# Reordering the end of a two-layer transformer tower on one Trainium2 core

## The chip, the cores and the metric

The kernel runs on one core of one Trainium2 (trn2) chip. The metric is the device time of one execution in microseconds (us): the median of the runs. The profiled execution is one run of its own; its span reaches from its first to its last recorded instruction.

## The reference

64 images of 64x64x3 become 1024 tokens (16 patches each) of width D = 256. Then, in float32:

```
h = patches @ W.T + b + pos_emb
h = h + attn0(layernorm(h))            # 16 heads of 64, causal
h = h + fp8_ffn(layernorm(h))          # relu, hidden 1024, fp8-rounded hidden and w2
h = h + attn1(layernorm(h))            # the same shape, with ALiBi
x = layernorm(h)
s = max(|x|, 1e-12)/127 per token;  r = max|rhs|/127 per column
h = h + (round(x/s) @ round(rhs/r)) * s * r
```

Attention is within one image of 16 tokens, so scores stand in blocks of 16 (kept in windows of 32 keys). Layer norm has no gain or bias. 1/std comes from (var + eps) to the power -0.5 on GpSimd.

## The kernel before

Tokens are cut into 8 tiles of 128, the tiles into two halves of four. `h` is [128, 8, 256] in SBUF. One attention of one half is a pass: passes 0 and 1 are layer 0, passes 2 and 3 are layer 1; the feed-forward part lies between passes 1 and 2. Weights and activations of the projections are split into a high and a low float32r part, and every product has three terms (high-high, high-low, low-high).

Each engine has its own written-out program (`@block.tensor` and so on), so all orders are by hand. Engines meet only at semaphores. TensorE (PE) writes into two rings of PSUM: four "A" banks (`uses_of_a`, L66) emptied by ScalarE (ACT), and two "D" slots of two banks each (`uses_of_d`, L107) emptied by VectorE (DVE). A use of a ring waits until the use that lies one ring length before it is emptied (`a_use` L434, `d_use` L443). The D ring has one pair of counters, `dve_full` and `dve_emptied`.

A pass has four units of four heads. Its work on each engine:

- PE (L645): eight `project_v` and eight pairs of `project_qk` (L475, six matmuls of 512 columns each), `scores` (L515) per unit into a D slot, `attend` (L533) per unit into two A banks, and the output projection `out_hi` (L553, L554) and `out_lo` (L562). The output of the four tiles lies in two D uses, `(p, "out", 0)` and `(p, "out", 1)`, one bank per tile.
- DVE (L1103): per unit `softmax_shift` (mask or ALiBi from PSUM L1123, row maximum, subtraction) and, after ACT's exponential, `softmax_finish` (row sum, scaling, four 32x32-block transposes L1157 into `pt`). At the pass's end it adds the projection to `h` (L1183), takes `bn_stats` (L937) and makes mean and variance by hand in six small instructions (L945 to L954).
- ACT (L823): evicts each A bank in the order of issue (q L770, k L775, v L784, attended values twice L801: full and rounded), with `exp(p, unit)` (L788) in between.
- GpSimd (POOL): low parts of attended values (`split_o` L385) and of transposed tokens (L356), the bias added to `h` (L392), `power` (L348).

PE works one pass ahead where it can: between `attend(p, 2)` and the last output projections, `fill` and `fill_more` issue q and k of pairs 0 and 1 of the next pass. In the next pass the order is v 0, `scores` of unit 0, v 1, and so on. DVE takes the scores of unit 0 only after the additions to `h`.

The end: `quantise_tokens(6, 0, ...)` (L968) for half 0 runs on DVE after the last softmax of pass 3; PE transposes the int8 values (held in bf16, L468) in `fill_more` of pass 3 and multiplies half 0 (`int8_product`, L608) after everything else. Half 1 is quantised in two tile pairs, the first partly on POOL (L368, L371, L374). Products lie in D slots; DVE scales all of them by row and column (L1003), POOL adds `h` for tiles 0 to 5 (L428), DVE for tiles 6 and 7 (L1246), and four DMAs of 256 KB (L323) write the result.

Of the kernel before, what the change touches and what calls it, by code (L numbers as in the profile page):

```python
# [31 lines left out]
P = 128  # L32
# [36 lines left out]
def uses_of_a():  # L69
# [6 lines left out]
    for p in range(PASSES):  # L76
# [5 lines left out]
        order += [(p, "v", 5), *qk(p, 6, 7), (p, "v", 6), (p, "o", 2), (p, "o", 3), (p, "v", 7)]  # L82
        if p < PASSES - 1:
            order += [("x", p, i) for i in range(HT)]
        order += [(p, "o", 4), (p, "o", 5)]
        if p == 1:
            order += [("f", 0, 0), ("f", 0, 1)]
        elif p < PASSES - 1:
            order += qk(p + 1, 0)
        else:  # L90
            order += [("rhs", 0), ("rhs", 1), ("scale", 0), ("scale", 1)]
        order += [(p, "o", 6), (p, "o", 7)]
# [6 lines left out]
        elif p < PASSES - 1:  # L99
            order += qk(p + 1, 1)  # L100
        else:
            order += [("int8", 0, i) for i in range(HT)]
    order += [("int8", 1, i) for i in range(HT)]
# [3 lines left out]
def uses_of_d():  # L107

    order = [("embed", s) for s in range(HALVES * D_OUT)]
    for p in range(PASSES):  # L110
        order += [(p, "s", unit) for unit in range(UNITS)]
        order += [(p, "out", s) for s in range(D_OUT)]
        if p == 1:
            order += [("down", half, s) for half in range(HALVES) for s in range(D_OUT)]
    order += [("product", half, s) for half in range(HALVES) for s in range(D_OUT)]
# [6 lines left out]
def build(nc, t):  # L122

    with ExitStack() as ctx:
# [31 lines left out]
        ones = sb("ones", [P, P])  # L156

# [30 lines left out]
        scaled = work[:, 6 * HALF:10 * HALF].rearrange("p (i d) -> p i d", i=TILES)  # L188
# [16 lines left out]
        y = ot[:, 0:4, :].rearrange("p k (i d) -> p (k i) d", d=D)  # L205
# [5 lines left out]
        halves = sb("halves", [P, 4, HT])  # L211
        idle = sb("idle", [P, 1])
        mean = sb("mean", [P, TILES])
# [10 lines left out]
        trec = sb("trec", [P, HT])  # L224

# [8 lines left out]
        dve_full = sem("dve_full")  # L234
        dve_emptied = sem("dve_emptied")
# [5 lines left out]
        xq_ready = sem("xq_ready")  # L241
        var_ready = sem("var_ready")
        rstd_ready = sem("rstd_ready")
        xt_lo = sem("xt_lo")
        o_even = sem("o_even")
        o_lo = sem("o_lo")
# [7 lines left out]
        trec_ready = sem("trec_ready")  # L254
        rounding = sem("rounding")
        y_ready = sem("y_ready")
# [48 lines left out]

        block = ctx.enter_context(nc.Block())

        @block.sync
        def _(sp):
            for name, dst, src in loads:  # L310
                if name == "wqkv1_0":
                    sp.wait_ge(dve_full, D_AT[1, "s", UNITS - 1] + 1)
                if name == "rT":
                    sp.wait_ge(dve_full, D_AT[1, "out", D_OUT - 1] + 1)
# [3 lines left out]
            for i in range(TILES // 2):  # L318
                if i < TILES // 2 - 1:
                    sp.wait_ge(y_ready, 2 * i + 2)  # L320
                else:
                    sp.wait_ge(y_last, 2)
                sp.dma_start(out[:, 2 * i:2 * i + 2, :], y[:, 2 * i:2 * i + 2, :]).then_inc(y_out, 16)  # L323
            sp.wait_ge(y_out, 16 * (TILES // 2))

        @block.gpsimd
        def _(pool):
# [7 lines left out]
            pool.memset(mhalf[:, :], -0.5).then_inc(consts, 1)  # L335

# [5 lines left out]
            pool.wait_ge(consts, 4)  # L342
# [20 lines left out]
            def quantise_tokens():  # L363

                x = xn[:, 0:2, :]
                pool.wait_ge(trec_ready, 1)
                for i in range(2):
                    pool.tensor_scalar(xn[:, i, :], xn[:, i, :], trec[:, i:i + 1], MAGIC, ALU.mult, ALU.add)\  # L368
                        .then_inc(rounding, 1)
                pool.wait_ge(rounding, 2)  # L370
                pool.tensor_scalar(x, x, MAGIC + INT8_MAX, MAGIC - INT8_MAX, ALU.min, ALU.max).then_inc(rounding, 1)  # L371
                power(8, 1, 2, HT)
                pool.wait_ge(rounding, 3)
                pool.tensor_scalar(xq[:, 0:2, :], x, MAGIC, None, ALU.subtract).then_inc(rounding, 1)  # L374

            def attention(p, normalised):
# [27 lines left out]
                split_o(6)  # L404
                split_o(7)
# [17 lines left out]
            quantise_tokens()  # L423

            for i in range(0, TILES - 2, 2):
                pool.wait_ge(dve_emptied, D_AT["product", i // HT, i % HT // 2] + 1)
                for e in range(2):
                    pool.tensor_tensor(y[:, i + e, :], scaled[:, i + e, :], h[:, i + e, :], ALU.add)\  # L428
                        .then_inc(y_ready, 1)
        @block.tensor  # L430
        def _(pe):
# [11 lines left out]
            def d_use(key):  # L443
# [4 lines left out]
                if n >= D_RING:  # L448
                    pe.wait_ge(dve_emptied, n + 1 - D_RING)
                return dslot[n % D_RING]  # L450
# [51 lines left out]
            def scores(p, unit):  # L502

                pe.wait_ge(act_emptied, A[p, "k", 2 * unit + 1] + 1)
                slot = d_use((p, "s", unit))
# [11 lines left out]
                mm.then_inc(dve_full, 1)  # L517

            def attend(p, unit):
# [4 lines left out]
                out = [a_use((p, "o", 2 * unit + c)) for c in range(2)]  # L524
                for j in range(2):
                    pair = 2 * unit + j
                    for i in range(HT):
# [8 lines left out]
                mm.then_inc(act_full, 2)  # L536

            slots = {}

            def out_hi(p, pairs, tiles=range(HT)):  # L540
# [3 lines left out]
                for i in tiles:  # L544
                    if pairs[0] == 0:
                        if i == 0:
                            pe.wait_ge(wo_lo_ready, 2 * layer + 2)
                        if i % 2 == 0:
                            slots[i // 2] = d_use((p, "out", i // 2))
                    out = slots[i // 2][:, i % 2, 0:D]  # L550
# [760 lines left out]
```

## Time and profile before

| | us |
|---|---|
| median of 3 runs | 315.37 (315.07 to 316.15) |
| profiled execution, its own time | 315.15 |
| its span | 313.4 |
| PE busy | 288.8 (92%) |
| DVE busy | 229.0 (73%) |
| ACT busy | 156.8 (50%) |
| POOL busy | 90.3 (29%) |

Busy times are sums over instructions of one engine; the shares are of the span and say nothing of which engine waits for which. The mean granted TensorE clock is 0.971 of full speed. The chain that ended last is 58% PE and 26% DVE.

### The profile page before, as it was taken

How to read it: one execution, taken by the hardware profiler on the slowest of the kernel's cores; microseconds unless marked ns; L12 is line 12 of the kernel's file. 1: busy time of each engine (PE TensorE's matmuls, PEld its weight loads, DVE VectorE, ACT ScalarE, POOL GpSimd, SP SyncE). 2: the span in 40 equal slices, each digit the busy share in tenths (PEclk: the TensorE clock that was granted, in tenths of full speed). 3: DMA queues.
4: the chain of work that ended last, by engine and by line, in shares of the span. 5: the costliest groups of instructions: out<-in, count | busy, mean ns of one | idle time of the engine just before them, and what ended most of it. 6: DMA issues, size and time to landing. Idle time of an engine off the chain costs nothing.

```text
span 313.4 us, 7807 instructions
## 1 busy us (share of the span) xinstructions
PE 288.8 (92%) x3364; PEld 239.6 (76%) x3364; DVE 229.0 (73%) x456; ACT 156.8 (50%) x270; POOL 90.3 (29%) x99
## 2 busy tenths in 40 slices
PE   8999999998999999999998999999999999988522
PEld 7778778888888788979886777788988778777401
DVE  0069699998449978952687998697807669789495
ACT  1037784773724376563868334568462446724300
POOL 3010510324515020633340450034353103303463
PEclk9999999999999999999999999999999999997955
DMA  6999400000000000400930000000000000000003
GB/s 189 291 391 411 150 3 2 2 3 0 4 0 2 2 2 3 135 4 0 311 127 0 1 2 3 0 2 2 2 2 2 2 0 2 2 3 2 0 0 134
DMA packets 9265, 17.19 MB, mean 55 GB/s; under 512 B 1424, under 2 KB 6928, under 8 KB 8720
## 3 DMA queue, kind: packets, MB, share of 16 engines
q1 hardware_dynamic: 9232, 16.71, 15.2%
q8 instruction: 26, 0.43, 0.6%
q14 instruction: 7, 0.06, 0.1%
HBM read 15.66 MB, written 1.05 MB: 53 GB/s over the span
## 4 chain that ended last, share of the span: by engine, by line
PE 58%; DVE 26%; ACT 4%; DMA 3%; issue 3%; SPq 3%; POOL 1%; DVEq 0%; ACTq 0%
PE banks L475 38%; DVE pt L1157 6%; DVE work L1123 5%; PE banks L533 4%; PE dslot L515 4%; PE dslot L553 4%; PE dslot L554 3%; DMA work<-wqkv_dram 3%; PE dslot L562 3%; SPq L315 3%; DVE work L1147 2%; DVE wqkv L1013 2%; DVE rowsum L1142 1%; POOL xt L356 1%; DVE work L1131 1%
## 5 line engine op out<-in xcount | busy, mean ns | idle before, releaser
L475 PE MATMUL banks<-xt,wqkv 128*128 128x512 f32 x384 | 93.2, 396 | 0.7 <-POOL xt L356 0.6
L475 PEld LDWEIGHTS banks<-xt,wqkv 128*128 128x128 f32 x384 | 71.5, 188 | 18.5 <-POOL xt L356 0.9
L475 PE MATMUL banks<-wqkv,xt 128*128 128x512 f32 x192 | 51.5, 404 | 0.0
L1157 DVE STREAM_TRANSPOSE pt<-work 32x512 f32<-32x512 f32 x64 | 45.0, 703 | 1.2
L385 POOL TENSOR_TENSOR ot_lo<-ot_full,ot_hi 128x512 fp32r<-128x512 f32 x16 | 20.3, 1287 | 74.1 <-ACT ot_hi L801 74.1
L475 PEld LDWEIGHTS banks<-wqkv,xt 128*128 128x128 f32 x192 | 34.8, 188 | 8.1
L385 POOL TENSOR_TENSOR ot_lo<-early,ot_hi 128x512 fp32r<-128x512 f32 x16 | 20.2, 1286 | 65.8 <-ACT ot_hi L801 65.8
L554 PE MATMUL dslot<-wo_lo,ot_hi 128*128 128x256 f32 x128 | 31.9, 285 | 0.0
L784 ACT ACTIVATE work<-banks 128x512 f32<-128x512 f32 x24 | 14.2, 597 | 29.0 <-PE banks L475 26.5
L1183 DVE TENSOR_TENSOR h<-dslot,h 128x256 f32<-128x256 f32 x16 | 6.0, 415 | 29.7 <-PE dslot L562 29.7
L348 POOL TENSOR_TENSOR rstd<-veps,mhalf 128x4 f32<-128x4 f32 (+1 forms) x9 | 9.5, 1056 | 53.5 <-DVE veps L954 53.5
L554 PEld LDWEIGHTS dslot<-wo_lo,ot_hi 128*128 128x128 f32 x128 | 24.7, 193 | 0.1
L1123 DVE TENSOR_TENSOR work<-dslot,keep 32x512 f32<-32x512 f32 x32 | 22.0, 687 | 2.7 <-PE dslot L515 1.7
L1142 DVE TENSOR_REDUCE rowsum<-work 128x16 f32<-128x512 f32 x16 | 11.0, 685 | 17.0 <-ACT work L788 17.0
L475 PE MATMUL banks<-xt,w 128*128 128x512 f32 x96 | 23.2, 397 | 0.0
L1123 DVE TENSOR_TENSOR work<-dslot,alibi 32x512 f32<-32x512 f32 x32 | 22.0, 687 | 1.0
L801 ACT ACTIVATE ot_hi<-banks,bqkv 128x512 fp32r<-128x512 f32 x32 | 22.0, 689 | 0.0
L475 PEld LDWEIGHTS banks<-xt,w 128*128 128x128 f32 x96 | 17.7, 187 | 4.2
L356 POOL TENSOR_TENSOR xt<-xt_full,xt 128x256 fp32r<-128x256 f32 x20 | 15.5, 804 | 10.7 <-ACT xt L753 10.7
L770 ACT ACTIVATE work<-banks,bq 128x512 f32<-128x512 f32 x16 | 11.1, 693 | 14.8 <-PE banks L475 14.8
L533 PEld LDWEIGHTS banks<-pt,work 64*64 64x64 f32 x768 | 13.9, 138 | 5.7 <-issue 3.5
L788 ACT ACTIVATE work<-work 128x512 f32<-128x512 f32 x16 | 10.0, 626 | 15.3 <-DVE work L1136 15.3
(118 smaller groups left out, 511.1 us busy)
## 6 DMA issues: line engine op xcount, KB each, us to landing
work<-wqkv_dram SPq DMA_DIRECT2D x6, 512.0 KB, 10.3
early<-wqkv_dram SPq DMA_DIRECT2D x6, 512.0 KB, 5.7
ot<-w_dram SPq DMA_DIRECT2D x2, 1024.0 KB, 13.4
early<-patches_dram SPq DMA_DIRECT2D x2, 768.0 KB, 8.6
wo<-wo_dram SPq DMA_DIRECT2D x1, 1024.0 KB, 13.5
early<-wo_dram SPq DMA_DIRECT2D x1, 1024.0 KB, 9.2
out_dram<-ot SPq DMA_DIRECT2D x4, 256.0 KB, 2.2
early<-tok_w_dram SPq DMA_DIRECT2D x6, 128.0 KB, 2.8
```

Of the source, the lines that this page charges most:

```text
L356: pool.tensor_tensor(xt[:, LO, :, cols], xt_full[:, :, cols], xt[:, HI, :, cols].bitcast(F32), ALU.subtract).then_inc(xt_lo, 1)
L385: pool.tensor_tensor(ot_lo[layer][:, pair, :], ot_full[layer][:, pair, :], ot_hi[:, pair, :].bitcast(F32), ALU.subtract).then_inc(o_lo, 1)
L475: mm = pe.matmul(out, lhsT(a, k), rhs(b, k), start=((k, a, b) == terms[0]), stop=((k, a, b) == terms[-1]))
L515: mm = pe.matmul(slot[rows, e, at:at + HP], qt[pair % 4][dims, cols], kt[pair % 4][dims, cols], start=True, stop=True)
L533: mm = pe.matmul(out[c][e * DH:(e + 1) * DH, at:at + HP], v[pair // 4 * HT + i][rows, head * DH:(head + 1) * DH], pt[rows, unit % 2, (e * ...
L553: pe.matmul(out, ot_hi[:, k, cols], wo_hi[layer][k], start=(k == 0), stop=False)
L554: pe.matmul(out, ot_hi[:, k, cols], wo_lo[layer][:, k, :], start=False, stop=False)
L784: act.activation(v[n], filled((p, "v", n))[:, :], ACT.Copy).then_inc(act_emptied, 1)
L801: ins = act.activation(dst[:, pair + j, :].rearrange("p (i c k) -> p i c k", c=2, k=HP), src, ACT.Identity, bias=bqkv[layer][:, 2 * PAIRS ...
L1123: ins = dve.tensor_tensor(dst, src, m, ALU.mult if layer == 0 else ALU.add)
L1142: step(dve.tensor_reduce(rowsum[:, :], s, AX.X, ALU.add))
L1157: last = dve.transpose(pt[rows, q % 2, :, near], S[rows, q % 2, :, :])
```

## The change

1. **D slots.** Each slot gets its own pair of semaphores (`slot_full[i]`, `slot_emptied[i]`). The output of a pass is one D use `(p, "out")` of four tiles in two banks, tiles 0 and 1 in the first bank. Each bank is opened by a matmul with `start=True` over its 512 columns: in passes 0 to 2 the bf16 identity times a column of zeros, in pass 3 the float32 identity times `h`, so that in pass 3 the bank holds h + projection and DVE's addition goes away. `out_first` tells that the first bank is full.
2. **Scores ahead.** For p = 0 and 2, `fill_more` is q and k of pair 1 and then `scores(p + 1, 0)`, and stands ahead of `out_hi(p, (4, 5))`. DVE does `softmax_shift(p + 1, 0)` before the additions to `h`; ACT does `exp(p + 1, 0)` first in the next pass.
3. **Exponentials.** From pass 1 on, `exp(p, 1)` and `exp(p, 2)` stand ahead of the evictions of q and k of pairs 5 and 7, and in pass 2 `exp(p, 0)` ahead of q 3.
4. **Statistics.** Mean and variance come from `bn_aggr` per tile and one addition of eps.
5. **End, half 0.** ACT centres the tokens (`centre(6, ...)`, four instructions) in pass 3 after v 1; DVE makes the factors (`factors(6, ...)`: an absolute maximum over four tiles and seven small instructions) between `softmax_shift(3, 1)` and `softmax_finish(3, 1)`; POOL quantises (four multiplications, two clampings, two subtractions) after `split_o(1)`. PE runs `turn_rhs` and `turn_quantised` after v 6, ahead of `attend(3, 1)`, and both int8 products after v 7. Products lie in A banks; ACT scales them by row, POOL by column and adds `h` (`finish`), ahead of `split_o(4)`. `attend(3, 2)` stands ahead of the output projection.
6. **End, half 1.** The last unit's attended values come in two groups of one pair each (`apart`); ACT rounds them (`round_o`) and DVE makes the low part straight from PSUM (`split_last`, two instructions a pair). Statistics read PSUM. ACT centres and keeps `h` (`keep_h`), DVE makes factors and quantises both tile pairs, PE transposes and multiplies pair by pair, ACT scales tiles 4 and 5 by row and POOL finishes them; DVE scales and adds tiles 6 and 7, each written by its own DMA of 128 KB.

```diff
@@ PE, attention(p) @@
-                    scores(p, 0)
+                    if p == HALVES:
+                        scores(p, 0)
...
                 project_v(p, 6)
+                if p == PASSES - 1:
+                    turn_rhs()
+                    turn_quantised()
                 attend(p, 1)
                 scores(p, 3)
                 project_v(p, 7)
                 if p < PASSES - 1:
                     turn(p, normalised)
+                else:
+                    int8_product(0, 0)
+                    int8_product(0, 1)
+                    attend(p, 2)
                 for tiles in ((0, 1), (2, 3)):
                     out_hi(p, range(4), tiles)
                     out_lo(p, range(4), tiles)
-                attend(p, 2)
-                fill()
                 if p < PASSES - 1:
+                    attend(p, 2)
+                    fill()
                     attend(p, 3)
+                    fill_more()
                     out_hi(p, (4, 5))
                     out_lo(p, (4, 5))
-                    fill_more()
@@ PE @@
+            def open_bank(p, bank, i):
+                if p < PASSES - 1:
+                    pe.matmul(bank, identb[:, :], zeros[:, 0:1].broadcast_to([P, 2 * D]), start=True, stop=False)
+                else:
+                    pe.wait_ge(h_biased, PASSES)
+                    pe.matmul(bank, ident[:, :], h[:, HT + i:HT + i + 2, :].rearrange("p i d -> p (i d)"),
+                              start=True, stop=False)
...
+            def next_scores(p):
+                project_qk(p, 1)
+                scores(p, 0)
...
+            for s in range(D_OUT):
+                pe.wait_ge(xq_ready, D_OUT + s + 1)
+                int8_transpose(1, 2 * s)
+                int8_transpose(1, 2 * s + 1)
+                int8_product(1, s)
@@ ACT, attention(p) @@
+                if p % HALVES == 1:
+                    exp(p, 0)
                 empty_v(p, 0)
                 empty_v(p, 1)
+                if p == PASSES - 1:
+                    centre(6, 0, 0, HT)
...
-                empty_qk(p, 6, 7)
-                exp(p, 2)
+                empty_qk(p, 6)
+                if p > 0:
+                    exp(p, 2)
+                empty_qk(p, 7)
...
                 empty_v(p, 6)
+                if p == PASSES - 1:
+                    empty_rhs()
+                    empty_int8(0)
                 empty_o(p, 1)
@@ POOL, attention(p) @@
                 split_o(1)
+                if p == PASSES - 1:
+                    quantise_tokens()
                 split_o(2)
                 split_o(3)
                 if p < PASSES - 1:
                     split_all(p)
+                else:
+                    pool.wait_ge(act_emptied, A["scale", KD - 1] + 1)
+                    finish(0)
+                    finish(2)
@@ DVE, attention(p) @@
+                if half == 0:
+                    softmax_shift(p, 0)
+                    normalise(norm, 1)
+                    softmax_finish(p, 0)
+                else:
+                    softmax_finish(p, 0)
+                    if p < PASSES - 1:
+                        normalise(norm, 0)
...
                 if p == PASSES - 1:
-                    quantise_tokens(6, 0, 0, HT)
+                    split_last(6)
+                    split_last(7)
+                    ... bn_stats from PSUM, statistics, per tile pair
+                    return
+                if half == 0:
+                    softmax_shift(p + 1, 0)
...
             attention(3)
-            dve.wait_ge(act_emptied, A["scale", KD - 1] + 1)
-            int8_scale(0, 0)
-            quantise_tokens(8, 1, HT // 2, HT)
-            int8_scale(0, 1)
-            int8_scale(1, 0)
-            int8_scale(1, 1)
+            factors(7, 1, 0, 2)
+            quantise_tokens(2, 0, 2)
+            factors(8, 1, 2, HT)
+            quantise_tokens(3, 2, HT)
```

## Rows read from the trace of the kernel before

**Rows 1.** Windows: stretch, length, busy time (count) per engine, clock, DMA share, GB/s.
```profile
270.00:285.00 15.00, 11.97 (x222) 10.74 (x215) 13.82 (x21) 7.12 (x14) 5.09 (x4) 1.00 0.01 3
285.00:300.00 15.00, 9.80 (x121) 8.43 (x120) 10.04 (x33) 3.51 (x8) 4.31 (x6) 0.84 0.00 1
300.00:313.40 13.40, 3.37 (x19) 1.71 (x16) 9.44 (x26) 1.32 (x4) 6.88 (x9) 0.50 0.23 78
```
**Rows 2.** Waits of PE over the whole span: total us, times, longest.
```profile
PE dslot L608 <- DVE h L1183: 4.1, 1, 4.1
PE banks L468 <- POOL w2q L374: 3.0, 1, 3.0
...
PE banks L597 <- ACT ot_hi L801: 2.3, 1, 2.3
PE dslot L553 <- DVE work L1123: 1.5, 2, 0.8
...
PE banks L533 <- DVE pt L1157: 0.8, 2, 0.6
```
**Rows 3.** Windows around the place where the clock falls in pass 3.
```profile
281.00:284.90 3.90, 1.63 (x16) 1.46 (x15) 3.83 (x6) 3.47 (x8) 2.52 (x2) 1.00 0.00 0
284.90:288.30 3.40, 3.40 (x63) 3.18 (x65) 3.26 (x10) 0.00 (x0) 0.03 (x1) 0.50 0.02 5
```
**Rows 4.** Timeline, end of pass 2: start, us, engine, line, work.
```profile
228.14 0.69 ACT L775 ACTIVATE work<-banks,bqkv 128x512 f32<-128x512 f32 x1
231.05 0.70 ACT L801 ACTIVATE ot_hi<-banks,bqkv 128x512 fp32r<-128x512 f32 x1
237.70 1.56 PE L475 MATMUL banks<-wqkv,xt 128*128 128x512 f32 x6
239.19 1.16 PE L515 MATMUL dslot<-work 64*64 64x64 f32 x64
```
**Rows 5.** Price of matmuls: timeline of the embedding, chain of waits in pass 3.
```profile
25.36 2.76 PE L635 MATMUL dslot<-early 128*128 128x256 f32 x12
250.04 8.59 PE banks L475 x36
```
**Rows 6.** Timeline of pass 3 before its end, PE and DVE.
```profile
269.18 1.16 PE L533 MATMUL banks<-pt,work 64*64 64x64 f32 x64
273.74 2.84 DVE L1123 TENSOR_TENSOR work<-dslot,alibi 32x512 f32<-32x512 f32 x4
280.46 2.85 DVE L1157 STREAM_TRANSPOSE pt<-work 32x512 f32<-32x512 f32 x4
...
292.74 0.73 PE L562 MATMUL dslot<-wo_hi,ot_lo 128*128 128x256 f32 x4
```
**Rows 7.** Timeline: the quantisation's pieces on ACT and POOL.
```profile
291.13 1.22 ACT L759 ACTIVATE early<-banks 128x256 bf16<-128x256 bf16 x4
298.81 0.94 POOL L368 TENSOR_SCALAR xn<-xn,trec 128x256 f32<-128x256 f32 x2 [2.10 <-DVE trec L985]
299.85 0.61 POOL L371 TENSOR_SCALAR xn<-xn 128x512 f32<-128x512 f32 x1
301.85 1.54 POOL L374 TENSOR_SCALAR w2q<-xn 128x512 bf16<-128x512 f32 x1
```
**Rows 8.** Timeline of the last 20 us, DVE and POOL.
```profile
293.58 0.76 DVE L1183 TENSOR_TENSOR h<-dslot,h 128x256 f32<-128x256 f32 x2 [3.54 <-PE dslot L562]
296.00 0.71 POOL L348 TENSOR_TENSOR rstd<-veps,mhalf 128x2 f32<-128x2 f32 x1 [3.32 <-DVE veps L954]
301.97 0.96 DVE L977 TENSOR_SCALAR xn<-h,mean,rstd 128x256 f32<-128x256 f32 x2
305.68 0.43 DVE L995 TENSOR_SCALAR w2q<-xn 128x512 bf16<-128x512 f32 x1
307.67 1.73 DVE L1003 SCALAR_TENSOR_TENSOR work<-dslot,tscale,rsb 128x256 f32<-128x256 f32 x4 [0.78 <-PE dslot L608]
309.43 1.22 DVE L1246 TENSOR_TENSOR ot<-work,h 128x256 f32<-128x256 f32 x2
```

More of the change, by code:

```diff
@@ L100, in uses_of_a @@
             order += qk(p + 1, 1)
-        else:
-            order += [("int8", 0, i) for i in range(HT)]
-    order += [("int8", 1, i) for i in range(HT)]
+    for s in range(D_OUT):
+        order += [("int8", 1, 2 * s), ("int8", 1, 2 * s + 1), ("product", 1, s)]
     return {key: n for n, key in enumerate(order)}
@@ L111, in uses_of_d @@
         order += [(p, "s", unit) for unit in range(UNITS)]
-        order += [(p, "out", s) for s in range(D_OUT)]
+        order += [(p, "out")]
         if p == 1:
             order += [("down", half, s) for half in range(HALVES) for s in range(D_OUT)]
-    order += [("product", half, s) for half in range(HALVES) for s in range(D_OUT)]
     return {key: n for n, key in enumerate(order)}
@@ L422, in _ @@
             power(7, 1, 0, 2)
[L423 to L429, printed above, removed]
+            power(8, 1, 2, HT)
+            finish(HT)
         @block.tensor
@@ L504, in scores @@
                 pe.wait_ge(act_emptied, A[p, "k", 2 * unit + 1] + 1)
-                slot = d_use((p, "s", unit))
+                slot, full = d_use((p, "s", unit))
                 for j in range(2):
@@ L523, in attend @@
                 pe.wait_ge(pt_ready, p * UNITS + unit + 1)
-                out = [a_use((p, "o", 2 * unit + c)) for c in range(2)]
+                apart = p == PASSES - 1 and unit == UNITS - 1
+                if not apart:
+                    out = [a_use((p, "o", 2 * unit + c)) for c in range(2)]
                 for j in range(2):
                     pair = 2 * unit + j
+                    if apart:
+                        out = [a_use((p, "o", pair)), a_use((p, "o", pair, "b"))]
                     for i in range(HT):
@@ L579, in down @@
                     pe.wait_ge(act_emptied, A["f", half, KH - 1] + 1)
-                slot = d_use(("down", half, s))
+                slot, full = d_use(("down", half, s))
                 for e in range(2):
@@ L753, in empty_turn, with empty_int8 @@
                     act.activation(xt[:, HI, :, cols], src, ACT.Copy).then_inc(act_emptied, 1)
-            def empty_int8(half):
-                for i in range(HT):
+            def empty_int8(half, first=0, last=HT):
+                for i in range(first, last):
                     src = filled(("int8", half, i))[:, 0:D // 2].bitcast(BF16).rearrange("p (k n) -> p k n", k=KD)
@@ L1174, in attention @@
+                softmax_finish(p, 3)
                 if p == PASSES - 1:
-                    quantise_tokens(6, 0, 0, HT)
+                    split_last(6)
+                    split_last(7)
+                    n = D_AT[p, "out"]
+                    for s in range(D_OUT):
+                        if s == 0:
+                            dve.wait_ge(out_first, p + 1)
+                        else:
+                            dve.wait_ge(slot_full[n % D_RING], n // D_RING + 1)
+                        for i in (2 * s, 2 * s + 1):
+                            step(dve.bn_stats(stats[:, i, :], out_of(dslot[n % D_RING], i)))
+                        statistics(half, 2 * s, 2 * s + 2)
+                    return
```

501 lines of the change are left out of this document (298 added, 203 removed).

## The prediction, made before the changed kernel ran

> **What bounds the kernel now.** I read the windows by stage first, then PE's waits, then the timeline of the last two passes. Up to 270 us PE is the limit: the long waits of [rows 2] (4.1, 3.0 and 2.3 us, and half of the 1.5 us) belong to the end, and in the passes only 0.8 us (L553, for the D slot of the fourth unit's scores, pass 0) and 0.8 us (L533, for `pt`: 0.2 in pass 0, 0.6 in pass 1) are lost. So in passes 0 to 2 the time is PE's own work, and anything added to PE there is paid in full. From 270 us on PE is no longer full: busy 11.97 of 15, 9.80 of 15, then 3.37 of 13.4 us, while DVE is busy 13.82, 10.04 and 9.44 [rows 1]. There a serial chain over DVE, POOL, ACT and PE sets the end: DVE sees the first output tiles at 293.58 [rows 8] and the span ends 19.8 us later.
>
> **Passes 0 to 2.** All positions below are in the profiled execution's time (span 313.4, own time 315.15, so 1.75 us lie outside the span).
>
> Opening a bank costs PE 512 columns. A single-pass matmul of 512 columns goes by every 8.59/36 = 0.239 us [rows 5]. The zeros have a bf16 identity as weights, so I take this row's price: 2 x 0.24 = 0.47 us per pass. It can hardly be below half of it or above the float32 price below (0.9 us), so 0.2 to 1.8 us per pass are the ends; I stay at the nearest row.
>
> Scores ahead: the 1.09 us of PE (1.16 in [rows 4] with the pipeline's end) are moved, not removed. But `scores(p+1, 0)` now stands directly behind the k projection that it reads. In pass 2, ACT's four evictions of `attend(2, 3)`, 0.58 apart, the last from 231.05, put its end near 229.2; q and k of pair 1 then take 2 x 6 x 0.239 = 2.8 us, to 232.0. ACT is free of them at 231.65, then evicts q (0.6 to the next start) and k (0.69), to 232.9 [rows 4]. PE stands 0.95 us. Before, out_hi(4, 5) and out_lo(4, 5) lay there and hid this. Same in pass 0: twice 0.95. Between 0 (ACT keeps up) and 1.4 (all three evictions late).
>
> Gained: the output no longer takes the D slot of the fourth unit's scores, so the 0.8 us of L553 in pass 0 goes; DVE starts the second half with one shift done, so L533's 0.2 and 0.6 us should go. The exponentials ahead of evictions bring DVE 1 to 2 us earlier per unit, but DVE is not awaited in these passes; ACT may now stand for a shift with evictions behind it. The k of pair 6 is out about when the shift is done, so it stands some 0.1 to 0.3 us while PE has four banks: I cost it at 0. `bn_aggr` and the eps addition replace six small instructions and are hidden behind PE too.
>
> Sum at the start of pass 3's first v: pass 0: +0.47 + 0.95 - 0.8 - 0.2 = +0.4; pass 1: +0.47 - 0.6 = -0.1; pass 2: +0.47 + 0.95 = +1.4. In all +1.7, and 1.09 of scores are already done: 237.86 + 2.8 = 240.65.
>
> **Pass 3.** Before, 237.86 to 269.18 are 31.3 us, of them 1.09 scores [rows 4, 6]. So v 6 is issued at 240.65 + 30.25 = 270.9. There `turn_rhs` and `turn_quantised` now stand. POOL: `attend(3, 0)` ends at 261.4, its eviction and two split_o bring POOL to 265.2; then 4 x 0.47 + 2 x 0.61 + 2 x 1.54 = 6.2 us [rows 7] to 271.4. This is not the last to come: the A ring is. ACT must evict v 6 (to 271.6), two rhs banks, two scale banks and two int8 banks (0.3 each, 1.22/4, [rows 7]) before `attend(3, 1)` gets its second bank, at 273.4. PE works 1.1 us of these 2.5 and stands 1.4.
> Then: attend and scores 2.0 to 275.4; v 7 1.4; eight bf16 matmuls of 256 columns 0.9, to 277.7; attend(3, 2) 1.1, to 278.8; first output part. An output tile pair over pairs 0 to 3 is 24 matmuls of 256 columns, half of 0.239 us each: 2.87. In front of each a float32 opening of 512 columns: 12 records of 256 columns take 2.76 - 0.2, 0.22 each, and a float32 matmul of 256 columns is two records [rows 5], so 0.87. Together 7.5, to 286.25. Out_hi(4, 5) 1.9, to 288.1. DVE: the fourth unit took 273.74 to 283.31, 9.6 us [rows 6]; now from 275.5 to 285.1. So PE, not `pt`, is late, with 2.9 us of slack for DVE. attend(3, 3) to 289.15, out_lo(4, 5) to 290.1, out_hi(6, 7) to 291.05. `split_last` starts when ACT has rounded pair 6 (289.45): four reads of PSUM at 0.43 (1.73/4, [rows 8]) end at 291.2, PE stands 0.2. DVE sees the first tiles 0.84 after out_lo's start (292.74 against 293.58 before, [rows 6, 8]): 292.15, and the next pair 1.4 later. That is 1.4 us earlier than before, although 1.7 came later into the pass.
>
> **The end.** DVE: second pair's stats and moments 293.55 + 0.75 + 0.5 = 294.8 (the first pair's, ACT's centring and POOL's 0.71 us power [rows 8] lie beside it). Factors and quantising of a pair: before, 301.97 to 306.11 = 4.15 us [rows 8] with normalising (about 1.0) in it; now 3.15. Two pairs: 301.1. From the last subtraction's end (306.11) to the scaling of the last product before is at most 309.43 - 0.87 - 306.11 = 2.45 us [rows 8]; I take 2.3: 303.4. Scaling 0.87, additions 1.0 (1.22 before, beside POOL [rows 8]): 305.3. After the last addition before came 313.4 - 310.65 = 2.75: end at 308.0. The saving here: half 0's product, scaling and addition (6 of 8 scaling instructions on DVE's tail) are gone, and only tiles 6 and 7 are behind the last product. 308.0 is 5.4 us under 313.4: 315.15 - 5.4 = 309.75 in its own terms, or 309.9 against the median of 315.37, which is 0.2 higher. I forecast 309.8.
>
> **POOL beside DVE.** In [rows 7] the same 512 elements took 0.61 us on POOL at L371 and 1.54 at L374, and during the latter DVE ran the two of L977 in 0.96 [rows 8]. The Trainium skill, "SBUF — State Buffer", section "Who interferes with whom", has a rule for it: VectorE and GpSimd share a port pair by an exclusive lock, and a VectorE instruction with two SBUF inputs waits out a GpSimd instruction that reads SBUF, and the other way round. By that rule moving quantisation and `finish` (12 us of POOL) beside the softmax holds DVE in its two subtractions and scalings per unit; the slack of 2.9 us would be mostly used, and the sum would stay.
>
> **Rivals.**
> 1. The clock falls in pass 3. Before, PE was busy 1.63 of 3.9 us and then ran 3.4 us at 0.50, which is 1.2 of 2.4 GHz [rows 3]. Now it is busy 1.1 of 2.5 us at 271 to 273.4, so the same can happen there: half of 3.4 us is lost, 1.7, giving 311.5. Against it: the low stretch is shorter and dense work lies on both sides. 20%.
> 2. The end is less short than I sum it. It is a chain of some 30 dependent steps on four engines; if the new ones (three small steps in the factors, ACT between product and POOL, DMA by tile) cost 0.1 us more each, or the last pair is held by the evictions in front of it, it gives 312.3. 10%.
> 3. Slower: PE waits in `turn_quantised` for POOL, with `attend(3, 1)`, `scores(3, 3)` and the whole rest behind it. If all its POOL instructions go at 2.5 times their price, as L374 against L371, the 6.2 us become 15.5: ready at 280.8 instead of 272.6, +8.2, and the clock falls too (+1.7): 319.7. It is slower than before from 5.6 us late on. For it: eight instructions beside a busy DVE. Against it: the 1.54 is in my sum already, and much of DVE's work then is PSUM reads and transposes. 5%.
> 4. The move ahead doesn't do what it says, and the boundary waits don't come either (ACT is earlier than I think): 308.2. 10%.
>
> **How the numbers follow.** My forecast holds 55%, with its own range 308.6 to 311.0. The range from 307.8 to 312.8 takes in rivals 1, 2 and 4 nearly whole. A measurement here can tell 0.3% (0.9 us) from no change. Faster by more: 0.90; within: 0.03; slower: 0.07.
>
> **What would show it.** Right: PE's waits for `scores(1, 0)` and `scores(3, 0)` of about 1 us each, for ACT's k; v of pass 3 starting 2.8 us later than 237.86; a PE low stretch at 271 to 273.4 ended by ACT's evictions and no wait for POOL in L468 there; DVE's first statistics from PSUM near 292.2; DVE's last addition ending near 305.3. Wrong: DVE or `pt` being awaited at `attend(3, 3)`, a clock of 0.5 ahead of 290, or a last stretch after the first output tiles longer than 17 us instead of 15.8.

## The result and the profile after

The changed kernel takes 307.54 us (median of 4 runs, 306.96 to 307.83), the kernel before 315.76 us in the same comparison (4 runs, 315.07 to 316.26): a ratio of 0.9739, 95% interval 0.9712 to 0.9765. It is faster by 8.2 us, where 5.6 were forecast. The time lies 0.26 us below the range of 307.8 to 312.8. The profiled execution took 307.42 us, with a span of 305.3 and a mean granted clock of 0.985 (before: 315.15, 313.4, 0.971).

The windows of the changed kernel, columns as in [rows 1]; the busy times stand in the order PE, PEld (PE's weight loads), DVE, ACT, POOL:

```profile
270.00:285.00 15.00, 14.77 (x274) 12.49 (x273) 9.40 (x14) 9.04 (x21) 11.88 (x13) 1.00 0.12 38
285.00:300.00 15.00, 8.62 (x119) 7.01 (x117) 9.60 (x34) 6.09 (x16) 2.91 (x5) 0.88 0.00 0
300.00:305.30 5.30, 1.01 (x4) 0.44 (x4) 1.63 (x4) 0.10 (x1) 1.58 (x3) 0.50 0.30 99
```

Against [rows 1]: from 270 to 285 us PE went from 11.97 to 14.77 us busy of 15, and the last window is 5.3 us long instead of 13.4. Behind 285 us DVE is busy 11.23 us in all, where it was 19.48. The work of half 0 has left the tail, and POOL carries it inside pass 3 (5.09 became 11.88).

PE's waits over the span of the changed kernel (total us, times, longest):

```profile
PE banks L506 <- DVE w2q L1137: 5.3, 2, 4.4
PE dslot L553 <- ACT work L841: 1.6, 2, 0.8
PE banks L666 <- ACT early L825: 1.4, 2, 0.7
PE banks L575 <- DVE pt L1301: 1.2, 1, 1.2
```

Gone are the waits of [rows 2] for `h` (4.1), for POOL's quantised tokens (3.0) and for ACT's attended values (2.3). What is left of the end is one chain: L506 waits for DVE to quantise the last two tile pairs. The second row is the price of the scores ahead: L553 waits twice 0.8 us for ACT's k. The last row, 1.2 us for `pt` in pass 0, was 0.2 before.

Pass 3 and the end in the changed kernel's timeline (start, duration, engine, line, shapes, count, idle time before and who ended it):

```profile
263.44 2.29 POOL L385 TENSOR_SCALAR xn<-xn,factor 128x256 f32<-128x256 f32 x4
265.82 1.32 POOL L390 TENSOR_SCALAR xn<-xn 128x512 f32<-128x512 f32 x2
267.22 3.38 POOL L394 TENSOR_SCALAR w2q<-xn 128x512 bf16<-128x512 f32 x2
268.71 0.40 PE L653 MATMUL banks<-identb,rhs 128*128 128x128 bf16 x4
270.66 0.40 PE L506 MATMUL banks<-identb,w2q 128*128 128x128 bf16 x4 [0.19 <-ACT early L825]
271.09 1.16 PE L575 MATMUL banks<-pt,work 64*64 64x64 f32 x64
...
290.23 0.76 DVE L1337 BATCH_NORM_STATS2 stats<-dslot 128x6 f32<-128x256 f32 x2 [0.84 <-PE dslot L621]
298.53 0.43 DVE L1137 TENSOR_SCALAR w2q<-xn 128x512 bf16<-128x512 f32 x1
301.38 0.87 DVE L1410 SCALAR_TENSOR_TENSOR early<-banks,tscale,rsb 128x256 f32<-128x256 f32 x2 [2.42 <-PE banks L666]
302.29 0.76 DVE L1416 TENSOR_TENSOR early<-early,h 128x256 f32<-128x256 f32 x2
```

`turn_rhs` starts at 268.71 and `attend(3, 1)` at 271.09: 2.4 us. POOL's three groups end at 270.60, so the last int8 transposes could not have gone sooner even with a free bank. DVE sees the first output tiles at 290.23; the end comes 15.1 us later (19.8 before).

To compare kernels I count positions from the start of the first `scores(0, 0)`. That point lies between 37.46 and 39.18 us from the span's start in the 17 profiled executions here. The landing of the patches has a part in it: PE's wait for that DMA (`early<-patches_dram`) is 0.4 us in the changed kernel and 1.5 in an experiment below whose scores start at 38.85. It is not the whole of it, since another waits 1.6 and starts at 38.11. With one profiled execution of each kernel it is not shown whether the beginning differs from kernel to kernel or from run to run. From there on two kernels with the same code up to a point agree within a few hundredths (`scores(1, 0)` at 48.79 to 48.82 in eight of them), and the kernel before and the same kernel with its tiles moved by 64 bytes, which differ in nothing else, agree to 0.10 at `scores(3, 1)` and 0.09 at the end. In us:

| from the first scores | before | forecast | after | after, tiles where they were |
|---|---|---|---|---|
| `scores(1, 1)` | 64.73 | 65.15 | 65.45 | 65.55 |
| `scores(2, 0)` | 145.19 | 145.48 | 144.87 | 145.59 |
| `scores(3, 1)` | 210.67 | 212.37 | 210.95 | 212.23 |
| DVE's first read of the output | 255.37 | 253.94 | 252.51 | 253.96 |
| end of the span | 275.19 | 269.79 | 267.58 | 269.05 |

The forecast column is the prediction's sum less 38.21, the position of the first scores in the trace that it was made from (`scores(3, 1)` by it at 240.65 + 11.02 - 1.09 = 250.58, where 11.02 are before's 237.86 to 248.88). DVE's first read of the output is the addition L1183 before and the statistics of L1337 after. The last column is the experiment on placement.

### The profile page after: what moved, and what is told of

It is laid out like the page before. It is cut to its first block, busy times and chain, and to the rows that moved or that the text cites. A ratio compares the mean times of both kernels' runs of the same rounds, so it can differ in the third digit from the quotient of the medians.

```text
span 305.3 us, 7845 instructions
## 1 busy us (share of the span) xinstructions
PE 287.3 (94%) x3371; PEld 239.8 (79%) x3374; DVE 220.8 (72%) x436; ACT 161.7 (53%) x286; POOL 98.1 (32%) x108
## 4 chain that ended last, share of the span: by engine, by line
PE 70%; DVE 17%; ACT 6%; issue 2%; SPq 2%; DMA 1%; POOL 1%; DVEq 0%; ACTq 0%
PE banks L513 40%; PE banks L575 5%; PE dslot L609 5%; PE dslot L621 4%; PE dslot L553 4%; PE dslot L610 4%; DVE pt L1301 4%; DVE work L1267 4%; PE dslot L693 3%; PE dslot L682 2%; SPq L332 2%; DMA early<-patches_dram 1%; POOL xt L374 1%; PE dslot L643 1%; PE banks L494 1%
## 5 line engine op out<-in xcount | busy, mean ns | idle before, releaser
L513 PE MATMUL banks<-xt,wqkv 128*128 128x512 f32 x384 | 92.0, 394 | 0.7 <-POOL xt L374 0.6
L420 POOL TENSOR_TENSOR ot_lo<-ot_full,ot_hi 128x512 fp32r<-128x512 f32 x14 | 17.9, 1300 | 53.5 <-ACT ot_hi L867 53.5
L610 PE MATMUL dslot<-wo_lo,ot_hi 128*128 128x256 f32 x128 | 30.6, 279 | 0.0
L867 ACT ACTIVATE ot_hi<-banks,bqkv 128x512 fp32r<-128x512 f32 x30 | 20.7, 688 | 0.0
L374 POOL TENSOR_TENSOR xt<-xt_full,xt 128x256 fp32r<-128x256 f32 x20 | 16.9, 876 | 10.7 <-ACT xt L819 10.7
L575 PE MATMUL banks<-pt,work 64*64 64x64 f32 x768 | 16.3, 222 | 1.2 <-DVE pt L1301 1.2
L609 PE MATMUL dslot<-wo_hi,ot_hi 128*128 128x256 f32 x64 | 16.7, 301 | 0.0
L889 ACT ACTIVATE work<-banks,b 128x512 fp8e4<-128x512 f32 x16 | 10.8, 689 | 10.6 <-PE banks L513 10.6
```

Source lines behind the costliest of these rows:

```text
L374: pool.tensor_tensor(xt[:, LO, :, cols], xt_full[:, :, cols], xt[:, HI, :, cols].bitcast(F32), ALU.subtract).then_inc(xt_lo, 1)
L420: pool.tensor_tensor(ot_lo[layer][:, pair, :], ot_full[layer][:, pair, :], ot_hi[:, pair, :].bitcast(F32), ALU.subtract).then_inc(o_lo, 1)
L513: mm = pe.matmul(out, lhsT(a, k), rhs(b, k), start=((k, a, b) == terms[0]), stop=((k, a, b) == terms[-1]))
L575: mm = pe.matmul(out[c][e * DH:(e + 1) * DH, at:at + HP], v[pair // 4 * HT + i][rows, head * DH:(head + 1) * DH], pt[rows, unit % 2, (e * ...
L609: pe.matmul(out, ot_hi[:, k, cols], wo_hi[layer][k], start=False, stop=False)
L610: pe.matmul(out, ot_hi[:, k, cols], wo_lo[layer][:, k, :], start=False, stop=False)
```

## The experiments

**Where the tiles lie.** A row that the prediction did not weigh: the change declares a tile `zeros` of 4 bytes behind `ones`, and the kernel's `sb` counts tiles from multiples of 32 bytes, so `rhs`, `h`, `xn`, `xt`, `work` and what follows lie 32 bytes further. By the declared sizes several of them lay 32 bytes off a multiple of 64 before. The first experiment gives the kernel before a 4-byte tile that nothing uses:

```
         ones = sb("ones", [P, P])
+        spare = sb("spare", [P, 2], BF16)
```

> The kernel before with one unused tile of 4 bytes per partition put in after the tile ones, where the changed kernel has its zeros: everything allocated later in SBUF lies a little further on, nothing else changes. In the traces so far 36 matmuls of 512 columns take 8.59 us in the kernel before and with bn_aggr alone, and 8.51 us in the changed kernel and in all that have its slots. If the place in SBUF does it: 8.51 here, 1.5 us less over the kernel, 313.6 against 315. Rival: the slot counters or opened banks do it; then 8.59 and no change.

Measured: 314.79 us, ratio 0.9987 (0.9971 to 1.0004). The 1.5 us expected did not come: in time alone it is not told from no change. In the trace it is: `scores(3, 1)` at 209.89 instead of 210.67, the end at 274.29 instead of 275.19, 0.9 us. The reverse, the changed kernel with `zeros` declared last:

```
-        zeros = sb("zeros", [P, 2], BF16)      # behind ones
...
         factor = sb("factor", [P, HT])
+        zeros = sb("zeros", [P, 2], BF16)
```

> The changed kernel with its 4-byte tile zeros declared last, so that rhs, h, xn, xt and work lie where they lay before (by the declared sizes 32 bytes off a multiple of 64; every tile starts at a multiple of 32). If the place decides: 36 matmuls of 512 columns take 8.59 us again, and counted from the first scores the last pass's scores(3, 1) come at 211.7 instead of 210.95, the end 0.9 us later: 268.5. Rival: another part of the change makes them faster; then 8.51 and 267.6.

Measured: 309.60 us, ratio 0.9828 (0.9808 to 0.9847), apart from the 0.9739 (0.9712 to 0.9765) of the changed kernel. In the trace `scores(3, 1)` comes at 212.23 and the end at 269.05, both later than expected. Its span is 2.6 us longer than the changed kernel's (307.9, 305.3): 1.1 of that lies ahead of the first scores (38.85, 37.72) and is not shown to be the placement's, 1.47 behind them. And the kernel before with 64 bytes instead of 32:

```
         ones = sb("ones", [P, P])
+        spare = [sb(f"spare{i}", [P, 8]) for i in range(2)]
```

> The kernel before with two unused tiles of 32 bytes after ones: a shift of 64 bytes. If it is the remainder to 64 bytes that decides, as e10 (a shift of 32) against before suggests: 8.59 us for 36 matmuls, as without a shift. Rival: any shift does it; then 8.51.

Measured: 315.14 us, ratio 1.0004 (0.9987 to 1.0022). The row that tells them apart is the chain of waits, a piece of 36 matmuls of 512 columns on PE (start, length, what). The changed kernel:

```profile
249.83 8.51 PE banks L513 x36
```

The kernel before with 32 bytes more:

```profile
184.13 8.51 PE banks L476 x36
```

The changed kernel with `zeros` last:

```profile
185.60 8.59 PE banks L513 x36
```

The kernel before with 64 bytes more:

```profile
184.49 8.59 PE banks L476 x36
```

The piece is 8.59 in the kernel before and 8.51 after a shift by 32 bytes; a shift by 64 gives 8.59 again, and taking the changed kernel's shift away does too. The code of the matmuls is the same in all four. So it is the placement. The piece mixes two kinds of matmul, and the timeline of pass 1 parts them: 24 that have `xt` as the operand streamed through PE (q, k), and 6 that stream `wqkv` (v), which lies ahead of `ones` and is not moved. The changed kernel:

```profile
101.68 1.56 PE L513 MATMUL banks<-wqkv,xt 128*128 128x512 f32 x6
105.76 5.67 PE L513 MATMUL banks<-xt,wqkv 128*128 128x512 f32 x24
```

The changed kernel with `zeros` last:

```profile
102.90 1.56 PE L513 MATMUL banks<-wqkv,xt 128*128 128x512 f32 x6
106.98 5.76 PE L513 MATMUL banks<-xt,wqkv 128*128 128x512 f32 x24
```

Only those that stream `xt` gain, 0.08 to 0.09 us in 24, some 3.3 ns each. The changed kernel has 384 of them on `wqkv` and 96 on `w`; 480 x 3.3 = 1.6 us is my estimate from these rows, and from the first scores the two kernels lie 1.47 apart at the end (269.05, 267.58). Why the kernel before gets only 0.9 from the same shift I have not followed. Why `xt` should be read faster from the moved place is not shown; only that it goes with the shift.

**The old end with parts 1 to 4.** The kernel before with per-slot semaphores, one D use for the output, `zeros` and its openings in all four passes, scores and exponentials ahead and `bn_aggr`, but with its own end:

```
-        order += [(p, "out", s) for s in range(D_OUT)]
+        order += [(p, "out")]
...
+                            pe.matmul(outs[p][0][:, i // 2, :], identb[:, :],
+                                      zeros[:, 0:1].broadcast_to([P, 2 * D]), start=True, stop=False)
```

> The kernel before with parts 1 to 4 of the change (own slot counters and opened banks, with zeros in pass 3 too, scores ahead, exponentials ahead, bn_aggr) and the old end. The forecast's sum (parts 1 to 4 cost +1.7 us by the start of pass 3, +0.5 for the openings of pass 3, -0.7 for its slot wait): 317.2 against 315.8. The rival read from the trace after (scores(3, 1) came 0.2 us earlier than before, not 1.8 later, because an opening costs less than 0.24 us and the matmuls go by faster): 315 to 315.8. In both the gain of the change is nearly all in the end.

Measured: 313.39 us, ratio 0.9938 (0.9916 to 0.9961), below both numbers of the expectation. It has the shift by 32 bytes. Against the kernel before so shifted, `scores(3, 1)` is 1.09 us later (210.98, 209.89), so these parts cost PE time up to there, but the end comes 1.97 earlier (272.32, 274.29), so they gain 3.06 behind it. The rest of the gain, 272.32 to 267.58 = 4.7 us in the traces and 0.9938 to 0.9739 in the ratios, is the new end's (parts 5 and 6, and the opening of pass 3 with `h`).

`bn_aggr` by itself, in the kernel before:

```
-                ...six small instructions on stats -> mean, veps
+                for i in range(first, last):
+                    step(dve.bn_aggr(moments[:, half * HT + i, :], stats[:, i, :]))
+                dve.tensor_scalar(veps..., moments[..., 1], EPS, None, ALU.add)
```

> The kernel before with part 4 alone (bn_aggr and one addition for the six small instructions). By both theories no change in the passes; up to 0.6 us less where statistics stand in the last 20 us (two sets, some 0.3 us each): 315.2 to 315.8. Its trace also tells whether 36 matmuls of 512 columns take 8.59 us (as before, then the 8.51 of after belongs to the changed kernel) or differ from run to run.

Measured: 314.65 us, 0.9988 (0.9971 to 1.0005): no difference that can be told in time. In the trace `scores(3, 1)` moves by 0.16, but the end by 0.91 (274.28, 275.19). It comes at the second tile pair's statistics, where POOL's `power` starts at 262.95 from the first scores in the kernel before and at 262.06 here:

```profile
301.16 0.70 POOL L348 TENSOR_TENSOR rstd<-veps,mhalf 128x2 f32<-128x2 f32 x1 [0.70 <-DVE veps L954]
```

```profile
300.48 0.70 POOL L347 TENSOR_TENSOR rstd<-veps,mhalf 128x2 f32<-128x2 f32 x1 [0.26 <-DVE veps L944]
```

So `bn_aggr` is hidden in the passes and not in the old end, and 0.9 of what parts 1 to 4 gain there is found with it alone.

**Scores ahead undone** (in the changed kernel):

```
                     attend(p, 3)
-                    fill_more()
                     out_hi(p, (4, 5))
                     out_lo(p, (4, 5))
+                    fill_more()        # without scores(p + 1, 0)
```

> The changed kernel with part 2 undone: scores of unit 0 in their own pass on PE, DVE and ACT. If the waits of about 1 us for ACT's k at two boundaries are what the move costs on PE and DVE's start is not needed: 1.3 us faster than after (two waits of 0.95 gone, the 0.6 us wait for pt in pass 1 back): 306.2. Rival: the earlier shift keeps DVE ahead of PE in pass 3 and beyond; then it is 1 us or more slower than after: 308.5.

Measured: 306.63 us, ratio 0.9727 (0.9701 to 0.9753). The intervals overlap, but the traces lie far apart: `scores(3, 1)` at 209.24 instead of 210.95 and the end at 265.83 instead of 267.58. Part 2 costs 1.7 us, two times 0.8 of it in the waits for ACT's k: by the traces the change is better without this part. The wait for `pt` in pass 1 stays away, so it was not the earlier shift that removed it.

**Scores later**, behind `out_hi(p, (4, 5))`:

```
                     out_hi(p, (4, 5))
+                    if p % HALVES == 0:
+                        scores(p + 1, 0)
                     out_lo(p, (4, 5))
```

> The changed kernel with the next pass's scores of unit 0 between out_hi(4, 5) and out_lo(4, 5), not ahead of them. The two waits of 0.8 to 0.95 us for ACT's k should be covered by sixteen matmuls (1.9 us), and DVE's early start kept: 1.7 us faster than after: 305.8. Rival: the wait turns up elsewhere (at attend(p, 3) for pt or for the slot), then within 0.5 of after.

Measured: 306.35 us, 0.9719 (0.9688 to 0.9749); `scores(3, 1)` at 210.04 and the end at 266.68, 0.9 before the changed kernel's. The trace has a single stop of 0.7 us in the midst of a unit's scores at 114.6 that no other has; without it this would come to about the level of the last one (an estimate: 266.0 against 265.83). Nothing shows what stopped it.

**Exponentials back** behind both evictions:

```
-                empty_qk(p, 6)
-                if p > 0:
-                    exp(p, 2)
-                empty_qk(p, 7)
+                empty_qk(p, 6, 7)
+                exp(p, 2)
...same for exp(p, 0) and exp(p, 1)
```

> The changed kernel with part 3 undone: exponentials behind the evictions as before. If PE is what sets the time in the passes and DVE has about 3 us of slack at attend(3, 3): no change, 307.5 within 0.3. Rival: the 1 to 2 us per unit on DVE are needed; then slower by 1 us or more.

Measured: 308.58 us, 0.9795 (0.9772 to 0.9817). PE's waits of this kernel:

```profile
PE banks L575 <- DVE pt L1291: 1.6, 2, 1.2
```

There is a second wait for `pt`, 0.4 us, in pass 1: part 3 is what removed it. The end is 0.53 later (268.11), where no change was expected. The timed difference is 1.0 us; its profiled execution also began its scores 1.27 later (38.99, 37.72).

**No openings in passes 0 to 2** (the first matmul of a bank has `start=True`, over the whole bank's first use):

```
-                        if i % 2 == 0:
+                        if i % 2 == 0 and p == PASSES - 1:
                             open_bank(...)
```

> The changed kernel without the opening matmuls of passes 0 to 2: the first matmul of each bank has start=True instead. If an opening costs its 0.24 us each, 1.4 us less (306.1). If most of it lies in the gap where PE waits at the entry of the output projection anyway (as the trace after shows, 0.17 us per pass): 0.5 us less (307.0).

Measured: 307.25 us, 0.9749 (0.9713 to 0.9785), not told from the changed kernel in time; the end is 0.5 earlier in the trace (267.04). PE's wait for `pt` in pass 0:

```profile
PE banks L575 <- DVE pt L1302: 1.6, 1, 1.6
```

It grows from 1.2 to 1.6: in pass 0 the opening stood in the shade of this wait and cost nothing. In pass 1 `attend(1, 3)` comes 0.33 earlier, in pass 2 `scores(3, 1)` gains a further 0.38.

**The low stretch of pass 3.** `turn_rhs` cut in two and put after v 1 and q/k 2, and `scores(3, 3)` ahead of `attend(3, 1)`:

```
                 if p == PASSES - 1:
-                    turn_rhs()
                     turn_quantised()
+                    scores(p, 3)
                 attend(p, 1)
```

> The changed kernel with the stretch at 269 to 271 us of pass 3 filled: turn_rhs is split and moved behind v 1 and q/k 2, and scores(3, 3) stands ahead of attend(3, 1). If the A ring (ACT's evictions) is what PE stands for there, 1.3 us less: 306.2. Rival: DVE or POOL is late next and the gain is lost at attend(3, 3): within 0.4 of after.

Measured: 309.63 us, 0.9826 (0.9797 to 0.9856): slower than the changed kernel, and than either number of the expectation. From the first scores the end is 1.6 later (269.16, 267.58); the rest of the timed 2.1 may be the later beginning (39.04). Its timeline:

```profile
271.47 0.40 PE L508 MATMUL banks<-identb,w2q 128*128 128x128 bf16 x4 [0.33 <-POOL w2q L396]
272.93 0.40 PE L508 MATMUL banks<-identb,w2q 128*128 128x128 bf16 x4 [1.06 <-POOL w2q L396]
```

With the ring out of the way, PE waits for POOL's two subtractions instead: the ring and POOL were late together. So POOL's instructions were moved ahead of `split_o(0)` in this kernel:

```
                 add_bias()
+                if p == PASSES - 1:
+                    quantise_tokens()
                 split_o(0)
                 split_o(1)
-                if p == PASSES - 1:
-                    quantise_tokens()
```

> The kernel e5 (turn_rhs early, scores(3, 3) ahead of attend(3, 1)) with POOL's quantisation ahead of split_o(0) instead of behind split_o(1). In e5 PE waited 1.4 us for POOL's two subtractions, and attend(3, 2) came 1.6 us later than in after, counted from the first scores. If POOL was the next limit: those 1.4 us go, the end comes 0 to 0.5 us earlier than after: 307.0 to 307.5. Rival: the moved scores and the ring cost it by themselves; then it stays near e5, 309.

Measured: 308.20 us, 0.9783 (0.9760 to 0.9805). The wait for POOL is gone, but the end is still 0.5 behind the changed kernel's (268.09, 267.58), so filling the low stretch gained nothing. What holds it now I have not followed.

**One DMA for tiles 6 and 7:**

```
-            for i in range(TILES - 2, TILES):
-                sp.wait_ge(y_last, i - TILES + 3)
-                sp.dma_start(out[:, i, :], y[:, i, :]).then_inc(y_out, 16)
+            sp.wait_ge(y_last, 2)
+            sp.dma_start(out[:, TILES - 2:TILES, :], y[:, TILES - 2:TILES, :]).then_inc(y_out, 16)
```

> The changed kernel with tiles 6 and 7 in one DMA of 256 KB instead of two of 128 KB. In the traces the span ends 2.25 us after DVE's last addition in after and 2.75 in before. If the split into two DMAs is what shortens it: 2.7 here, 0.4 to 0.5 us slower than after. Rival: it is the time of landing that varies between runs; then no change in the trace.

Measured: 308.35 us, 0.9780 (0.9758 to 0.9803). DVE's last additions in it:

```profile
302.99 0.76 DVE L1415 TENSOR_TENSOR early<-early,h 128x256 f32<-128x256 f32 x2
```

They end at 303.75 with the span at 306.3, 2.55 us; in the changed kernel 303.05 and 305.3, 2.25. The DMA issues of the changed kernel (queue, count, KB each, median us from issue to landing):

```profile
out_dram<-early SPq DMA_DIRECT2D x3, 256.0 KB, 2.2
out_dram<-early SPq DMA_DIRECT2D x2, 128.0 KB, 1.8
```

The half-sized transfer lands 0.4 us sooner, which is about the 0.3 gained. The rest of the timed 0.8 may be the later beginning (38.39, 37.72); one trace does not show it.

**Together.** Scores back, no openings in passes 0 to 2, POOL's quantising ahead of `split_o(0)`, the rest as changed:

> The changed kernel with scores(1, 0) and scores(3, 0) back in their own pass, no opening matmuls in passes 0 to 2, and POOL's quantisation ahead of split_o(0). From the traces counted from the first scores: -1.7 (e1) and -0.7 (e4), the POOL move hidden: 2.2 to 2.5 us less than after, 305.2. Rival: without openings DVE becomes the limit in pass 1, and only e1's part is left, 305.9.

Measured: 306.16 us, 0.9713 (0.9696 to 0.9731). With scores later, and the low stretch split, instead:

> As the last, but with the scores ahead kept and placed behind out_hi(4, 5), and turn_rhs and scores(3, 3) moved as in e5. From e2 (-1.6 without its one stall in issue), e4 (-0.7) and e11 (0 to -0.5): 2.3 to 2.8 us less than after, 305.0. Rival: as for e11, the moves in pass 3 cost more than they bring: 306 or more.

Measured: 306.19 us, 0.9720 (0.9697 to 0.9742); from the first scores it ends at 266.27, 1.3 before the changed kernel, where 2.3 to 2.8 were expected. And the first of these with `zeros` last and 32 bytes behind `b1`, which by the declared sizes puts every large tile at a multiple of 64 bytes:

```
         b1 = sb("b1", [P, KH])
+        spare = sb("spare", [P, 8])
```

> The kernel e12 with an unused tile of 32 bytes after b1 and zeros declared last: rhs to work stay at multiples of 64, and w2q, b2, ident, identb and ones come to such as well. If the rule holds for the moving operands w2q and ident too: up to 0.4 us less than e12, 305.8; otherwise e12's 306.2.

Measured: 305.49 us, 0.9699 (0.9666 to 0.9732), the fastest timed here. But from the first scores its end is at 265.34, that of its parent at 265.38, with pieces of 8.51 in both: its last 0.7 us are not shown to be more than the beginning (37.86, 38.72). So for `w2q` and `ident` no gain is shown. What is shown is 2.2 us between either and the changed kernel in the traces (267.58).

## Why the prediction was wrong in size

The direction and the chain were right; the measured time lies 2.3 us under the forecast and below its range. In spans, forecast 308.0 and measured 305.3:

- **Placement of the tiles, -1.47.** This is the step that failed: the sum takes "a single-pass matmul of 512 columns goes by every 8.59/36" from [rows 5] as a property of the instruction, and it was one of where its operands lay: 36 of them took 8.51 us in the changed kernel. With the tiles where they were the changed kernel takes 309.60 us, inside the range; that this is nearly the 309.8 of the forecast is partly luck, since its profiled execution began 0.6 us later than the sum has it (38.85, 38.21) and ended 0.7 earlier from there (269.05, 269.79).
- **The beginning, -0.49** (first scores at 37.72 instead of 38.21). The prediction took it over from one execution without a range of its own. Nothing shows that the change has a part in it.
- **The end, -0.78.** From the first output tiles to the end 15.85 were summed and 15.07 measured (290.23 to 305.3). First statistics to quantised: 8.73 (to 298.96) instead of 8.95. To the scaling: 2.42 instead of 2.3. Scaling and additions: 1.67 (301.38 to 303.05) instead of 1.9, since POOL's `finish` was over. From there to the end: 2.25 instead of 2.7, a price taken from a kernel that ends with a DMA of 256 KB; this is the largest of the end's mis-sized terms, and the experiment with one DMA gives 0.3 of it.

These three give -2.74 of -2.7. Outside the span 2.12 us were spent instead of 1.75 (+0.4), which leaves the -2.3 of the profiled execution.

**Passes 0 to 2**, with the tiles where they were: forecast +1.70 at `scores(3, 1)`, measured +1.56. That the sum is near is luck: by pass it was +0.42, -0.13 and +1.42, and +0.82, -0.42 and +1.16 were measured (`scores(1, 1)` at 65.55, `scores(2, 0)` at 145.59). Two of its steps in pass 0 were wrong, in opposite directions. "The 0.8 us of L553 in pass 0 goes": the wait went, and no time with it, because `attend(0, 3)` behind it waits for `pt` (0.2 before, 1.2 now) and stands at 43.87 to 43.90 from the first scores in all kernels. DVE's chain there starts no earlier, so a faster PE only waits. For the same reason the opening cost nothing there instead of 0.47. In passes 1 and 2 it cost 0.33 and 0.38. The boundary wait was 0.8 each, not 0.95, in the row that the prediction named. The 0.6 us for `pt` in pass 1 went, but not for the reason given: the exponentials ahead removed it (0.4 comes back without them), not the shift ahead, whose removal leaves it away. The prediction had put part 3 at nothing.

**Pass 3** came out as summed: from `scores(3, 1)` to DVE's first statistics 41.57 forecast (250.58 to 292.15), 41.56 measured (248.67 to 290.23), and 41.73 with the tiles where they were. The stretch ended after 2.4 us (2.5). It named ACT's ring alone as its end; that holds by a hair: POOL took 7.0 us, not 6.2, since L394's two are 3.38 and not 3.08 as twice [rows 7], and L385's four 2.29 and not 1.88.

**Rival 1** (the clock falls in pass 3) did not come: the granted clock stays at 1.00, 2.4 GHz, up to 296 us. Its ground was [rows 3], PE busy 1.63 of 3.9 us and 0.50 after it. The low stretch of the changed kernel and what follows:

```profile
268.70:271.10 2.40, 2.00 (x19) 1.31 (x18) 1.95 (x3) 2.16 (x8) 1.90 (x2) 1.00 0.00 0
281.00:288.30 7.30, 7.30 (x114) 6.84 (x112) 2.51 (x5) 1.27 (x2) 4.29 (x5) 1.00 0.16 51
290.00:296.00 6.00, 1.60 (x14) 1.40 (x12) 5.19 (x21) 2.77 (x8) 1.42 (x2) 1.00 0.00 0
```

PE is busy 2.00 of 2.4 us in it, not 1.1 of 2.5. The old end with parts 1 to 4 shows that the ground was weak anyway:

```profile
281.00:284.90 3.90, 1.63 (x36) 1.39 (x28) 3.82 (x7) 3.41 (x8) 2.10 (x2) 1.00 0.00 0
284.90:288.30 3.40, 3.40 (x84) 3.21 (x84) 3.23 (x9) 0.66 (x3) 0.65 (x1) 1.00 0.02 5
```

The same 1.63 of 3.9 us (other matmuls: 36 of them, where [rows 3] has 16), and the clock stays at 1.00. In the kernel before with 32 bytes more it does not fall there either and falls at 291.4 instead. These are single executions, so it is not shown that the edits moved the fall. Part of the 3.06 us that parts 1 to 4 gain behind `scores(3, 1)` may lie in this, and so may part of the change's own gain: the 3.4 us at 0.50 of [rows 3] cost the kernel before at most 1.7 (an estimate from the two clocks), and the changed kernel has no such stretch ahead of 296 us. I have not parted it from the rest. **Rival 2** went the other way: the steps of the end were cheaper, not dearer. **Rival 3**, the slower one, needed POOL at 2.5 times its price and had 1.1. **Rival 4**, no boundary waits, did not come: the waits are there. Its 308.2 is the nearest number to the measured time, by luck.

**POOL beside DVE.** The 16 scalings by the reciprocal row sum, both operands in SBUF, in the changed kernel (duration in ns, least, median, most):

```profile
L1291 DVE TENSOR_TENSOR work<-work,rinv x16: 691/692/1221, 46.3 to 279.2; 128x512 f32<-128x512 f32 x16
```

The 1.22 us stands at 97.66 beside POOL's bias addition (97.59, 3.27 us for four); most of the others have 0.69, the one at 267.09 too, though POOL's L394 runs from 267.22. The fourth unit of pass 3 took 9.72 us from its scores to its last transpose (273.25 to 282.97) beside POOL's `finish`, 9.6 before [rows 6]. The Trainium skill, "SBUF — State Buffer", section "Who interferes with whom", has it that a VectorE instruction with two SBUF inputs contends with a GpSimd instruction that reads SBUF, and that who issues first decides. The 1.22 against 0.69 agrees with it, and so does 0.69 where DVE was first; but all of it came to 0.15 us in the fourth unit, and did not use up most of the slack of 2.9 us, as the prediction worked out by that rule.

## What to carry to other kernels

Before summing a change, look whether it declares a tile or alters a size ahead of the large ones, and give the price of the densest matmul row a range of its own; then test with a tile that nothing uses. Removing a wait gains nothing where the next instruction on the engine waits for a chain that starts no earlier: follow the chain behind each removed wait to its next join. Judge small parts by positions counted from a common point in the traces: here parts worth 0.5 to 1.7 us were plain there while the intervals of the times overlapped. Read the end as well as the last pass: `bn_aggr` moved the one by 0.91 us and the other by 0.16.

## What the hardware showed that I had not expected

- 36 matmuls of 512 columns take 8.59 or 8.51 us, by a shift of the tiles by 32 bytes; 64 bytes make no difference. Only those that stream the moved `xt` change (24 in 5.76 or 5.67 us), those that stream `wqkv` do not (6 in 1.56).
- In one execution of each, the clock fell at 284.9 us in the kernel before and at 291.4 in the same kernel with 32 bytes more, and the same 1.63 us busy of 3.9 was followed by 0.50 in one kernel and 1.00 in another.
- The first scores begin at 37.5 to 39.2 us, a spread of 1.7 us, more than the 0.9 us that the times can tell apart.
